# Layer-norm statistics and FFN scale steps held in spare PSUM columns, one root for the FFN's two norms, and a new order of the engines' lists

## The diff under test

The means and variances of three layer norms (`mv_a`, `mv_y`, `mv_tok`) and four of the FFN's scale vectors now stand in 68 columns at the end of the PSUM bank in which VectorE keeps its running sums. The fold of the weights at the start uses banks 1 and 2 in place of 0 and 1. The two roots of the FFN's input norms become one. ScalarE's small second step of `mean_square` goes: the scale is put into the square, and GpSimd adds the epsilon. The lists of PE, ACT, DVE, GpSimd and SyncE are laid anew.

```diff
-F1_STEPS, S2_STEPS, WQ_STEPS, GATE_STEPS = 16, 6, 14, 8
+F1_STEPS, S2_STEPS, WQ_STEPS, GATE_STEPS = 10, 6, 15, 8
...
+        own = pAcc[:, ROWS_A * SIDE:ROWS_A * SIDE + OWN]
+        mv_a, mv_y = (own[:, i * 2 * NT:(i + 1) * 2 * NT].rearrange("p (n s) -> p n s", s=2) for i in range(2))
+        mv_tok = own[:, 4 * NT:4 * NT + 8].rearrange("p (n s) -> p n s", s=2)
+        mx_f, t_f, mm_f, inv_f = (own[:, 4 * NT + 8 + i * NT:4 * NT + 8 + (i + 1) * NT] for i in range(4))
...
             def mean_square(f, n, par):
                 m = rows_of(f, n)
                 act.wait_ge(f_y, (tile_no(f, n) + 1) * 2)
-                go(sq_f[0:m, :], y_f[0:m, :], ACT.Square, accum_out=s2[0:m, 0:1]).then_inc(f_ss, 1)
-                act.wait_ge(f_ss, tile_no(f, n) + 1)
-                go(s2[0:m, 1:2], s2[0:m, 0:1], ACT.Copy, scale=sm[par][0:m, 11, n:n + 1], bias=RMS_EPS).then_inc(f_e, 1)
+                go(sq_f[0:m, :], y_f[0:m, :], ACT.Square, scale=sm[par][0:m, 3, n:n + 1],
+                   accum_out=s2[0:m, 0:1]).then_inc(f_ss, 1)
...
             def hidden_root(f, n):
+                m = rows_of(f, n)
+                pool.wait_ge(f_ss, tile_no(f, n) + 1)
+                g.tensor_scalar(s2[0:m, 1:2], s2[0:m, 0:1], RMS_EPS, None, ALU.add).then_inc(f_e, 1)
                 pool.wait_ge(f_e, tile_no(f, n) + 1)
-                root(s2[0:rows_of(f, n), 1:2]).then_inc(rr_h, 1)
+                root(s2[0:m, 1:2]).then_inc(rr_h, 1)
...
-            def first_root(f, par):
-                pool.wait_ge(f1s, f * F1_STEPS + 3)
-                root(sm[par][:, 0, :]).then_inc(rs_f, 1)
-
-            def second_root(f, par):
-                pool.wait_ge(f1s, f * F1_STEPS + 8)
-                root(sm[par][:, 3, :]).then_inc(rr_f, 1)
+            def token_root(f, par):
+
+                pool.wait_ge(f1s, f * F1_STEPS + 2)
+                if not first(f) and not first(f - 1):
+                    pool.wait_ge(f1s, (f - 1) * F1_STEPS)
+                c1 = sm[par][:, 0, :]
+                g.tensor_scalar(c1, mv_f[:, :, 1], 1.0 + RMS_EPS, RMS_EPS * LN_EPS, ALU.mult, ALU.add).then_inc(rs_f, 1)
+                pool.wait_ge(rs_f, f + 1)
+                root(c1).then_inc(rr_f, 1)
...
                 done.then_inc(f1s, 1)
-                dve.wait_ge(f1s, base + 2)
-                v.tensor_scalar(rs, mv_f[:, :, 1], LN_EPS, None, ALU.add).then_inc(f1s, 1)
...
-            def token_scale_2(f, par):
-                base = f * F1_STEPS
-                rs, t1, ms, rr = (sm[par][:, j, :] for j in range(4))
-                dve.wait_ge(rs_f, f + 1)
-                v.tensor_tensor(t1, mv_f[:, :, 1], rs, ALU.mult).then_inc(f1s, 1)
-                dve.wait_ge(f1s, base + 6)
-                v.tensor_tensor(ms, t1, rs, ALU.mult).then_inc(f1s, 1)
-                dve.wait_ge(f1s, base + 7)
-                v.tensor_scalar(rr, ms, RMS_EPS, None, ALU.add).then_inc(f1s, 1)
...
                 dve.wait_ge(rr_f, f + 1)
-                done(v.tensor_tensor(c1, rs, rr, ALU.mult))
-                done(v.tensor_tensor(t1, mx, c1, ALU.mult))
-                done(v.tensor_scalar(mm_, t1, Q_EPS, None, ALU.max))
-                done(v.reciprocal(inv, mm_))
-                done(v.tensor_scalar(hd, mm_, c_ws[:, 8:9], None, ALU.mult))
-                done(v.scalar_tensor_tensor(kk, hd, 2.0, hd, ALU.mult, ALU.mult))
-                done(v.scalar_tensor_tensor(ks, kk, 1.0 / HID, kk, ALU.mult, ALU.mult))
-                v.scalar_tensor_tensor(qs, inv, 127.0, c1, ALU.mult, ALU.mult).then_inc(f1s, 1)
+                dve.wait_ge(f1s, count[0])
+                done(v.tensor_tensor(t_f, mx_f, c1, ALU.mult))
+                done(v.tensor_scalar(mm_f, t_f, Q_EPS, None, ALU.max))
+                done(v.reciprocal(inv_f, mm_f))
+                v.tensor_scalar(hd, mm_f, c_ws[:, 8:9], None, ALU.mult).then_inc(f1s, 1)
+                count[0] = count[0] + 1
+                done(v.scalar_tensor_tensor(qs, inv_f, 127.0, c1, ALU.mult, ALU.mult))
+                v.scalar_tensor_tensor(kk, hd, c_ws[:, 3:4], mm_f, ALU.mult, ALU.mult).then_inc(f1s, 1)
...
             def turn(it, par, on):    # of PE
                 if on[6]:
+                    rounded_token_transposes(it - 6, 0)
+                if on[5]:
+                    mlp_half(it - 5, 'qw2', U_Q2, hq)
+                if on[6]:
                     ffn_in(it - 6, 0)
+                if on[4]:
+                    layer_F3(it - 4, 0)
+                    layer_F3(it - 4, 1)
                 if on[5]:
                     mlp_wide(it - 5, 'kw2', U_K2, hk)
-                if on[4]:
-                    layer_F3(it - 4, 0)
                 if on[7]:
                     rounded_hidden_transposes(*last_tile(it - 7))
-                if on[4]:
-                    layer_F3(it - 4, 1)
+                if on[2]:
+                    embed_chunk(it - 2, EMB_GA, range(4, 6))
+                if on[5]:
+                    mlp_half(it - 5, 'kw2', U_K2, hk)
...
```

More of the change, by code:

```diff
@@ L4 @@
 from contextlib import ExitStack
+import math
 F32 = mybir.dt.float32
@@ L189, in build @@
         mv_f = sb("mv_f", [P, NT, 2])
-        sm = [sb(f"sm{i}", [P, 12, NT]) for i in range(2)]
+        sm = [sb(f"sm{i}", [P, 4, NT]) for i in range(2)]
         left = [sb(f"left{i}", [P, D]) for i in range(2)]
@@ L334, in build @@
         CELLS = [(img, t, (P, ROWS[2])[t]) for img in range(2) for t in range(2)]
-        FILL = [(t[:], 0.0) for t in (*padA, *padB, *sm, h_sb, y_sb, v_sb, sc2, mv_tok, mv_a, mv_y, mv_f, w_g)]
+        FILL = [(t[:], 0.0) for t in (*padA, *padB, *sm, h_sb, y_sb, v_sb, sc2, mv_f, w_g)]
         FILL += [(t[:, 0:1], 0.0) for t in (*accA, *accB)]
@@ L691, in turn @@
                 if on[5]:
-                    scores(it - 5, 0)
+                    scores(it - 5, 1)
+                if on[2]:
+                    embed_chunk(it - 2, EMB_LA, range(2, 4))
+                    embed_chunk(it - 2, EMB_LA, range(4, 6))
                 if on[6]:
@@ L1014, in turn @@
[L1014 to L1027, removed]
@@ L1091, in turn @@
                 if on[4]:
-                    mlp_out(it - 4, U_K1, hk, 'kb1', ACT.Gelu, 0)
+                    mlp_out(it - 4, U_Q1, hq, 'qb1', ACT.Gelu, 2)
+                if on[3]:
+                    products(it - 3, F2_, range(7, 8))
+                if on[2]:
+                    glob_out(it - 2)
+                if on[3]:
+                    products(it - 3, F2_, range(8, 9))
+                if on[6]:
+                    mean_square(it - 6, 3, par)
+                if on[1]:
+                    embed_out(it - 1, EMB_BB)
                 if on[6]:
                     rounded_tokens(it - 6, 4)
-                    if it - 6 in LEFT:
-                        round_tokens(it - 6, par, 5)
-                if on[3]:
-                    products(it - 3, F2_, range(7, 8))
-                    products(it - 3, F2_, range(8, 9))
+                if on[1]:
+                    products(it - 1, G_, range(0, 1))
+                if on[4]:
+                    mlp_out(it - 4, U_K1, hk, 'kb1', ACT.Gelu, 0)
                 if on[2]:
@@ L1164, in turn @@
                     products(it - 3, F3_, range(8, 9))
+                if on[5]:
+                    round_tokens(it - 5, odd, 0)
                 if on[2]:
                     loc_out(it - 2)
+                if on[4]:
+                    queries_out(it - 4, 0)
                 if on[5]:
                     rounded_tokens(it - 5, 0)
+                if on[1]:
+                    products(it - 1, G_, range(8, 9))
+                if on[5]:
+                    round_tokens(it - 5, odd, 1)
                 if on[4]:
@@ L1210, in turn @@
                 if on[5]:
-                    gate_tanh(it - 5, 1, odd)
+                    round_tokens(it - 5, odd, 3)
+                if on[2]:
+                    products(it - 2, F1_, range(6, 7))
+                if on[5]:
+                    round_hidden(it - 5, 0)
+                    round_tokens(it - 5, odd, 4)
+                    if it - 5 in LEFT:
+                        round_tokens(it - 5, odd, 5)
+                if on[2]:
+                    products(it - 2, F1_, range(7, 8))
+                    products(it - 2, F1_, range(8, 9))
@@ new lines, in turn @@
+                if on[1]:
+                    products(it - 1, L_, range(2, 3))
+                if on[5]:
+                    rounded_hidden(it - 5, 0)
+                    mean_square(it - 5, 1, odd)
+                if on[1]:
+                    products(it - 1, L_, range(3, 4))
+                    products(it - 1, L_, range(4, 5))
+                    products(it - 1, L_, range(5, 6))
+                    products(it - 1, L_, range(6, 7))
+                    embed_out(it - 1, EMB_LA)
+                if on[4]:
+                    mixed_values_out(it - 4, 0)
@@ new lines, in turn @@
+                if on[1]:
+                    if first(it - 1):
+                        weight_sums()
+                if on[5]:
```

(141 more changed lines are left out.)

403 lines of the change are left out of this document (152 added, 251 removed).

## The computation

```python
def _layernorm(x, axis=-1, eps=1e-05):
    m = jnp.mean(x, axis=axis, keepdims=True)
    v = jnp.var(x, axis=axis, keepdims=True)
    return (x - m) / jnp.sqrt(v + eps)

def rmsnorm(x, g):
    return x * jax.lax.rsqrt(jnp.mean(x * x, axis=-1, keepdims=True) + EPS_NORM) * g
def activation_quant(x):
    scale = 127.0 / jnp.maximum(jnp.max(jnp.abs(x), axis=-1, keepdims=True), EPS_Q)
    return jnp.clip(jnp.round(x * scale), -128, 127) / scale
def weight_quant(w):
    scale = 1.0 / jnp.maximum(jnp.mean(jnp.abs(w)), EPS_Q)
    return jnp.clip(jnp.round(w * scale), -1, 1) / scale
def bitlinear(x, w, g):
    x_norm = rmsnorm(x, g)
    x_q = x_norm + jax.lax.stop_gradient(activation_quant(x_norm) - x_norm)
    w_q = w + jax.lax.stop_gradient(weight_quant(w) - w)
    return jnp.einsum('bsd,od->bso', x_q, w_q)

h = bitlinear(x, w_in, g_in)
up, gate = jnp.split(h, 2, axis=-1)
y = jax.nn.silu(gate) * up
return bitlinear(y, w_out, g_out)
...
h = _L0_tok_ref(x, ...)                       # embeddings, depthwise layers, layer norm, class token
h = jnp.concatenate([h, txt], axis=1)         # 325 tokens of 192 an image
h = h + _L0_attn_ref(_layernorm(h, axis=-1), ...)
h = h + _L0_ffn_ref(_layernorm(h, axis=-1), ...)
```

## Baseline

| | |
|---|---|
| time, median of 3 runs | 1190.64 us (1188.54 to 1191.99) |
| the profiled execution, its time | 1191.17 us |
| its span | 1189.3 us |
| PE (TensorE) busy | 1056.8 us, 89% |
| DVE (VectorE) busy | 994.8 us, 84% |
| ACT (ScalarE) busy | 928.6 us, 78% |
| POOL (GpSimd) busy | 788.0 us, 66% |
| chain that ended last, shares of PE, ACT, DVE | 76%, 8%, 8% |

### One profiled run, no edit

One profiled execution on the slowest core, in us unless ns is written; L12 is line 12 of the kernel. 1 busy time (PEld: TensorE's weight loads), 2 busy tenths in 40 slices (PEclk: granted clock), 3 DMA queues, 4 the chain that ended last, 5 costly groups with the idle time before them and its releaser, 6 DMA issues.

```text
span 1189.3 us, 18745 instructions
## 1 busy us (share of the span) xinstructions
PE 1056.8 (89%) x5408; PEld 723.4 (61%) x5478; DVE 994.8 (84%) x2845; ACT 928.6 (78%) x2325; POOL 788.0 (66%) x834
## 2 busy tenths in 40 slices
PE   5777999999999999999999999999999986877533
PEld 3454585758676766667676758576767654544311
DVE  0896598999999999999898999999999996856643
ACT  3565777888989898998988888989898876665533
POOL 4346477777787778777787777777778756653421
PEclk9998999999999999999999999999999998988655
DMA  8110010100101010101010101101010000000000
GB/s 329 41 48 31 18 42 9 45 12 21 47 11 57 11 53 14 53 15 53 13 47 15 53 13 31 38 11 57 11 53 18 10 10 11 19 8 16 12 10 15
DMA packets 23685, 41.12 MB, mean 35 GB/s; under 512 B 3648, under 2 KB 20384, under 8 KB 21280
## 3 DMA queue, kind: packets, MB, share of 16 engines
q1 hardware_dynamic: 23584, 39.93, 10.0%
HBM read 31.02 MB, written 7.99 MB: 33 GB/s over the span
## 4 chain that ended last, share of the span: by engine, by line
PE 76%; ACT 8%; DVE 8%; issue 3%; POOL 2%; SPq 1%; DMA 1%; DVEq 0%; POOLq 0%; ACTq 0%
PE bank L462 15%; PE bank L492 7%; PE bank L581 6%; PE bank L494 5%; PE bank L440 5%; PE bank L441 4%; PE bank L503 3%; PE bank L502 3%; PE bank L522 2%; PE bank L603 2%; PE bank L523 2%; PE bank L651 2%; PE bank L444 2%; PE bank L443 2%; PE bank L445 2%
## 5 line engine op out<-in xcount | busy, mean ns | idle before, releaser
L1288 DVE SCALAR_TENSOR_TENSOR bank<-padA,c_col,bank 128x406 f32<-128x406 f32 x560 | 359.2, 642 | 10.8
L462 PE MATMUL bank<-x_sb,w_emb 128*128 128x392 f32 x576 | 220.0, 510 | 20.1 <-ACT padA L824 17.8
L879 ACT ACTIVATE prod<-padB,c_col 128x196 f32<-128x196 f32 x432 | 176.3, 449 | 19.4 <-DVE padB L1300 15.1
L462 PEld LDWEIGHTS bank<-x_sb,w_emb 128*128 128x128 f32 x576 | 105.7, 195 | 75.2 <-ACT padA L824 19.7
L1773 POOL TENSOR_TENSOR yg<-y_f,c_gout 128x512 f32<-128x512 f32 (+1 forms) x82 | 104.6, 1276 | 67.5 <-DVE y_f L1484 52.2
L879 ACT ACTIVATE early<-padB,c_col 128x196 f32<-128x196 f32 x288 | 114.6, 448 | 6.7 <-POOL accB L1804 6.2
L1789 POOL TENSOR_TENSOR prod<-prod 128x392 f32<-128x392 f32 x48 | 48.9, 1019 | 76.4 <-ACT prod L879 76.4
L581 PE MATMUL bank<-w_in,xq 128*128 128x512 bf16 (+2 forms) x258 | 77.1, 414 | 19.8 <-ACT xq L942 13.8
L1464 DVE SCALAR_TENSOR_TENSOR ya<-th,bank 128x512 f32<-128x512 f32 (+1 forms) x82 | 55.8, 681 | 41.0 <-ACT th L948 41.0
L948 ACT ACTIVATE th<-bank,sm 128x512 f32<-128x512 f32 (+1 forms) x82 | 56.2, 685 | 33.7 <-PE bank L581 32.2
L492 PE MATMUL bank<-xT,w_sq 128*128 128x325 f32 x192 | 68.1, 466 | 6.3 <-ACT hk L832 5.4
(11 more groups left out here) (223 smaller groups left out, 3097.5 us busy)
## 6 DMA issues: line engine op xcount, KB each, us to landing
x_sb<-xt SPq DMA_DIRECT2D x16, 1176.0 KB, 5.4
out<-o_sb SPq DMA_DIRECT2D x64, 96.0 KB
w_sq<-squares SPq DMA_DIRECT2D x1, 3840.0 KB, 16.1
h_sb<-txt SPq DMA_DIRECT2D x32, 51.8 KB
out<-o_sb SPq DMA_DIRECT2D x32, 48.0 KB
h_sb<-txt SPq DMA_DIRECT2D x32, 44.2 KB
w_in<-win SPq DMA_DIRECT2D x1, 1024.0 KB, 18.1
h<-h SPq DMA_DIRECT2D x16, 48.0 KB, 1.9
```

The source lines that it names most:

```text
L462: done = mm(pE[:, 0:2 * N_PATCH], w_emb[:, k, m, :], x_sb[:, k, :], start=k == 0, stop=k == KC - 1)
L879: made = go(grid(prod[ACC[s] ^ 1][:, k, :]), tap_view(padB[min(s, 2)], SIDE, k), ACT.Copy, scale=tapcol(s, 1, k))
L1288: v.scalar_tensor_tensor(grid(acc if k == TAPS - 1 else run), tap_view(pad, ROWS_A, k), tapcol(s, 0, k), grid(run), ALU.mult, ALU.add).the ...
```

## Measured

The edit hardly moved the run time (-0.24%).

The changed kernel takes 1186.88 us (median of 20 runs, 1182.09 to 1191.05), the kernel before 1190.62 us (20 runs, 1188.34 to 1192.37). The ratio is 0.9976, 95% interval 0.9966 to 0.9986: faster by a quarter of a per cent, 3.7 us by the medians and 2.9 by the ratio, about half of the 6.6 us that were forecast. The profiled execution took 1188.83 us, with a span of 1186.9.

The account below looks back on a forecast made before the run. With the pipeline full, TensorE was taken to bound the kernel; in the drain, FFN tiles waiting on each other, with token scales on the path. Sum: 1190.6 - 4 - 3.5 + 0.5 = 1183.6 us; predicted 1184, between 1173 and 1194.

Parts of the forecast that it names:

- within 0.3%: Whole kernel: the outcome class of a time within 0.3% of before, chance 0.20; faster had 0.66, slower 0.14.
- The middle is bound by TensorE: Full pipeline, 200 to 960 us: TensorE busy 98.6 of 100 us, no matmul removed, so most of 760 us stays.
- 4 us of waits return in the middle: Full pipeline: ScalarE relief and perhaps the new order return TensorE idle time, 0.3 us a pair, about 4 us over 13.
- The drain gains 3.5 us by the shorter scale chain: Drain, token scales: one root and six fewer steps save 1.5 us for the last pair, 1 us each for two before.
- twelve small steps: Last pair, between reduction of maxima and rounding: twelve steps of scales and hidden tile, besides the second root of 1.33 us.
- PSUM in place of SBUF changes little on the path: Small vectors: their placement in PSUM was claimed to change little on the path; no term in the sum.
- The added GpSimd step costs 0.5 us at the end: Hidden tile's root: GpSimd add replaces ScalarE's 0.29 us step, cancels at best, costs 0.5 us at the very end.
- The new order: Full pipeline: may return about as much TensorE idle time as ScalarE relief, or open other waits of that size.
- the order's risk in the full pipeline: Strongest contrary case: 0.6 us more TensorE wait in each of 13 pairs eats the drain's gain, ending near 1195 us.

## Looking back

### Why the prediction was off by half

The prediction was 1184 us, 6.6 us less than before. Measured were 1186.9 us, 3.7 less by the medians and 2.9 by the ratio, inside the range of 1173 to 1194. The change of 0.24% falls into the class "within 0.3%", to which I gave a chance of 0.20. The direction held and the sum did not.

**The main cause of the outcome.** The change has two parts. Its new steps (statistics and scale vectors in PSUM, one root, no second ScalarE step), with all five engines' lists left in the old order, took 1185.5 us, 5 us under the kernel before. The new lists then gave nothing: the whole change took 1.4 us more than that (2.1 by the ratios, whose intervals overlap). They shorten the fill by 7 us: VectorE's step `mix`, one a pair, first starts at 48.2 us and no longer at 55.5. They lengthen the drain, from the last `mix` to the end, by 10.5 us (225.6 against 215.1). Up to some 3 us of this may be the two profiled executions, whose spans lie 4.7 us apart where the medians lie 1.4. Most of the rest is one hold-up, when pair 14, the last but one (counted from 0), reaches the attention's layer norm. SyncE issues 24 small stores, 8.07 us, ahead of the loads of text and class token, and VectorE's statistics wait for the tokens and both loads. The pair's tokens are ready at 975.5 us and no longer at 983.0, but the statistics start at 987.0. With the loads issued ahead of the stores they started at 975.7 us, the changed kernel took 1176.4 us, 10.4 us less, and its drain fell to 214.0 us. The same move in the old lists, with the new steps, gave 3.9 us. The hold-up thus costs the new lists 6.5 us more than the old ones (6.1 by the ratios).

**The middle is bound by TensorE: right.** A pair of images takes 63.6 us in the full pipeline before and after, although over the whole run VectorE lost 29.4 us of work and ScalarE 17.0.

**4 us of waits return in the middle: wrong, the term was 0.** I took a wait on ScalarE, 3.8 us in 600, as what relief of ScalarE gives back. It left, and 4.2 us of waits for VectorE and ScalarE took its place in the new lists. With the old lists and the same relief it stayed, at 3.7 us in the same 600 us: it came from the order of the steps, and not from the load. That was to be suspected ahead, since the wait was always about 0.4 us on the same step.

**The drain gains 3.5 us by the shorter scale chain: right in mechanism, wrong in its sizes.** The chain runs from the end of the reduction of the maxima to the first rounding of the tokens. I gave the last pair 1.5 us of gain and the two pairs before it 1 us each. With the new steps in the old lists it was 0.95 us for the last pair (3.69 to 2.74), 2.96 for pair 14 (6.04 to 3.08) and 1.26 for pair 13 (6.83 to 5.57), 5.2 us together, and the drain was 5.4 us shorter. In the changed kernel the last pair's chain is 1.35 us, but the further 1.4 us come from the new order, which puts the steps of a hidden tile ahead of the reduction. (Where I counted twelve small steps in that chain, the trace has eleven of the scales and seven of the hidden tile.)

Pair 14 gained most because a multiply of six columns took 2.50 us there, beside GpSimd's add of the attention bias. The Trainium skill, "SBUF — State Buffer", section "Who interferes with whom", says that a VectorE instruction with two SBUF inputs contends with a GpSimd instruction that reads SBUF, and that the ports they share are an exclusive lock, where the order of issue decides which of the two waits. The trace agrees: the multiply started 0.14 us after the add and both ended at 1083.1 us. That multiply, the product of the two roots, goes with the second root. The one that then stands beside the add has one input in PSUM and took 0.16 us. I wrote that PSUM in place of SBUF changes little on the path. With the columns back in SBUF this multiply took 2.41 us, pair 14's chain 5.00 instead of 3.08, and the kernel 1187.0 instead of 1185.5 us. The intervals of these two times overlap, so the stall is shown and its share of the time is not.

**The added GpSimd step costs 0.5 us at the end: right, it was 0.4.** From the start of the very last tile's square on ScalarE to the start of its root on GpSimd it was 1.27 us before (1179.61 to 1180.88) and is 1.68 (1176.64 to 1178.32). The small step on ScalarE ran beside GpSimd's own multiply of 1.26 us, and the add that replaces it must stand behind that.

**The new order: priced at nothing in the fill and in the drain. This is the step that failed most.** I had no term for the fill. It gained 7.6 us. As the traces read, this is since ScalarE evicts the first two embeddings ahead of steps that wait for GpSimd and TensorE (24.9 against 28.7 us, then 29.9 against 38.7); no run moved these two alone. For the drain I had 3 us of gain, and it came out 5.1 us longer than before. That the two errors are of opposite sign, and the total still fell, is luck and not a merit of the sum. I had the order's risk in the full pipeline, as 0.6 us a pair. There it did not show, but the size was real: moving the masking of one image's scores a few steps up VectorE's list cost 0.7 us a pair and made the kernel 1196.2 us. Most of what the order did cost lay in the one turn with 24 small stores, which falls into the drain.

**What stays open.** The new lists lose 7 to 10 us in the drain against the old, and the late loads explain 6 to 6.5 of them. The rest may be what stands behind the late statistics. With such steps of VectorE and ScalarE put ahead, in the drain turns alone, the kernel took 1185.0 us, 2 to 3 us less, with intervals that overlap. GpSimd's list was left alone there: a root that waited 9.24 us for the statistics stood ahead of a sum that TensorE needed, and TensorE still waited 8.5 us. GpSimd's list was never changed by itself, and the two moves were not tried together. How much of the 10.4 us goes through the clock is open too: from 960 to 1000 us the granted clock was 0.83 in the changed kernel and 0.91 with the loads first.

### What to carry to other kernels

A gain in the fill of a pipeline is worth what the next fixed point lets through. Follow it to the drain and look for a queue, here SyncE's list with 8 us of small stores, that is in time only because the producers are late. Ask of a wait on an engine whether that engine was busy or its list had other steps first; here relief did not cure the latter. When one input comes late, look in every engine's list for what stands behind the step that waits for it. And price a short instruction on the critical chain by its longest instance in the trace, since a median hides the one that stands beside a long GpSimd operation.

### What the runs showed of the hardware

A VectorE multiply of 128x6 with both inputs in SBUF took from 0.16 to 2.50 us by what GpSimd did beside it (L1451 before: 156/266/2505 ns, min/median/max). With one input and the output in PSUM, and the engines' lists in the old order, all 16 of the multiply of the maxima by the root took 0.160 to 0.164 us; the same multiply with all three in SBUF took 153/758/2411 ns. The step behind it suffered as well: with the columns in SBUF a single-input `tensor_scalar` of the same size (L1445) had a mean of 0.753 us, with them in PSUM 0.173.

One issue of a store held SyncE's queue for 0.295 us at 3.8 KB, 0.569 at 48 KB and 0.353 at 96 KB (medians of the changed kernel), so it is not the size that sets it. The small ones follow each other every 0.34 us, and 24 of them held the queue for 8.05 to 8.07 us (before, changed, and changed with the loads issued first).

ScalarE's square of up to 128x512 took a median of 0.623 us without a scale vector (before; 82 instances, 0.616 to 0.667) and 0.713 with one (new steps in the old lists; 82 instances, 0.708 to 0.759).
